# The first-layer FFN computed for the picked experts only, from gathered tiles of 256 slots

**Profiler page.** One profiled execution on the slowest core, in us unless ns is written; L12 is line 12 of the kernel. 1 busy time (PEld: TensorE's weight loads), 2 busy tenths in 40 slices (PEclk: granted clock), 3 DMA queues, 4 the chain that ended last, 5 costly groups with the idle time before them and its releaser, 6 DMA issues.

```text
span 1971.9 us, 37979 instructions
## 1 busy us (share of the span) xinstructions
PE 1587.0 (80%) x12094; PEld 1153.6 (58%) x12094; DVE 1480.8 (75%) x6699; ACT 1377.7 (70%) x2782; POOL 996.3 (51%) x897
## 2 busy tenths in 40 slices
PE   4699988988898898899898889765888888896343
PEld 3455555655556556656555555554777787884232
DVE  5224788977877888986886888789677768888674
ACT  2356877876876886885786687545798889895442
POOL 2352732642462472381363255223778777773663
PEclk9899999999998999998999999856899999995555
DMA  4231121121130120121112012001222222210111
GB/s 158 58 125 39 49 92 29 50 101 23 40 117 9 48 101 24 45 92 44 39 48 93 29 42 109 4 12 44 74 68 80 71 79 69 73 62 20 41 45 31
DMA packets 42920, 117.03 MB, mean 59 GB/s; under 512 B 7425, under 2 KB 16402, under 8 KB 41938
## 3 DMA queue, kind: packets, MB, share of 16 engines
q1 hardware_dynamic: 27312, 74.87, 11.6%
q0 software_dynamic: 12928, 38.55, 6.2%
q10 hardware_dynamic: 2482, 1.19, 0.2%
HBM read 102.00 MB, written 46.66 MB: 75 GB/s over the span
## 4 chain that ended last, share of the span: by engine, by line
PE 32%; DVE 23%; ACT 16%; issue 13%; POOL 12%; DMA 0%; DVEq 0%; ACTq 0%; POOLq 0%
DVE xr L1364 7%; DVE top L1357 6%; PE ps L808 5%; DVE mx L1332 4%; POOL hb L1631 3%; PE ps L936 3%; ACT e L1147 3%; PE ps L898 3%; PE ps L886 2%; POOL w L1732 2%; ACT L1147 2%; DVE e L1371 2%; PE ps L799 2%; POOL slots_x L1720 1%; PE ps L838 1%
## 5 line engine op out<-in xcount | busy, mean ns | idle before, releaser
L1631 POOL TENSOR_TENSOR hb<-hb,gate 128x512 f32<-128x512 f32 x240 | 309.4, 1299 | 241.3 <-ACT hb L1100 240.1
L1364 DVE MATCH_REPLACE8 xr<-top,xr 128x96 f32<-128x96 f32 (+6 forms) x1344 | 402.6, 307 | 0.0
L1357 DVE MAX8 top<-xr 128x8 f32<-128x96 f32 (+6 forms) x1344 | 355.9, 311 | 8.2 <-DVE att L1409 7.0
L808 PE MATMUL ps<-hb,w 128*128 128x512 f32 x544 | 280.8, 606 | 0.0
L1332 DVE TENSOR_REDUCE mx<-ps 128x2 f32<-128x512 f32 x256 | 163.8, 687 | 144.2 <-PE ps L886 140.1
L1769 POOL TENSOR_TENSOR q<-full,high 128x256 fp32r<-128x256 f32 x64 | 46.9, 733 | 374.8 <-ACT high L1202 369.6
L1100 ACT ACTIVATE hb<-ps,b 128x512 f32<-128x512 f32 x272 | 182.5, 683 | 64.7 <-PE ps L801 63.3
L1371 DVE SCALAR_TENSOR_TENSOR e<-xr,e 128x448 f32<-128x448 f32 (+1 forms) x164 | 144.4, 880 | 100.1 <-ACT e L1147 97.2
L799 PE MATMUL ps<-xhi,w1hi 128*128 128x512 f32 x272 | 175.4, 645 | 15.3 <-ACT hb L1100 8.0
L1147 ACT ACTIVATE e<-ps,nm 128x32 f32<-128x32 f32 (+7 forms) x512 | 150.0, 388 | 23.0 <-DVE xr L1364 21.9
L907 PE MATMUL ps<-ident,e 128*128 128x128 f32 x768 | 135.6, 306 | 29.4 <-DVE e L1371 21.4
(11 more groups left out here) (252 smaller groups left out, 4286.7 us busy)
## 6 DMA issues: line engine op xcount, KB each, us to landing
gate<-gates_t SPq DMA_DIRECT2D x120, 256.0 KB, 3.2
raw<-in_w_dram SPq DMA_DIRECT2D x1, 2176.0 KB, 14.4
w<-in_w_dram SPq DMA_DIRECT2D x1, 2176.0 KB, 17.7
xall<-in_x_dram SPq DMA_DIRECT2D x4, 512.0 KB, 7.1
out_dram<-xall SPq DMA_DIRECT2D x8, 256.0 KB, 2.3
slots_x<-g,idx POOLq DMA_INDIRECT x64
w<-slots_y,slots POOLq DMA_INDIRECT x64, 2.5
wq<-in_wq_dram ACTq DMA_DIRECT2D x2, 256.0 KB
```

The costliest lines, as they stand in the source:

```text
L808: nc.tensor.matmul(ACC, w2[:, t, :], hb[:, t % HB, :], start=(t == 0), stop=False).then_inc(down_done, 1)
L1357: nc.vector.max(top, src).then_inc(top_found, 1)
L1364: nc.vector.match_replace(rest, top, src, TAKEN).then_inc(top_taken, 1)
L1631: nc.gpsimd.tensor_tensor(h, h, gate[:, e % 4, :], ALU.mult).then_inc(gated, 1)
```

**Starting point.**

| | before |
|---|---|
| time, median of 2 runs (lowest, highest) | 1977.09 us (1976.68, 1977.49) |
| profiled execution, its span | 1973.77 us, 1971.9 us |
| PE busy | 1587.0 us, 80% |
| DVE (VectorE) busy | 1480.8 us, 75% |
| ACT (ScalarE) busy | 1377.7 us, 70% |
| POOL (GpSimd) busy | 996.3 us, 51% |
| DMA | 117.03 MB, mean 59 GB/s |
| chain that ended last | PE 32%, DVE 23%, ACT 16%, issue 13%, POOL 12% |

**Reference program.**

```python
x = L0_attn_x                                   # 16 sequences x 256 tokens x 128, float32
xn = layernorm(x)
s = L0_attn(xn)                                 # 16 heads of 8, one key/value head, softmax over 256 keys
# L0_ffn(xn): a shared expert 128 -> 512 -> 128 and 15 routed experts 128 -> 256 -> 128
w = softmax(xn @ gW + gb); topv, topi = top_k(w, 3)
ffn = shared(xn) + sum over the 3 picks of topv * expert[topi](xn) + xn      # exact Gelu
x = x + s * silu(ffn)
xn = layernorm(x)
s = L1_attn(xn)                                 # 16 heads, causal, the 32 largest scores of a row kept
g = silu(L1_ffn(xn))                            # 8 experts of 512, top 2
out = x + s * g
```

**Change tried.** The gates of all tokens are found in the prologue, and with them, for each group of two chunks, a list of 26 tiles: each holds 256 slots of one expert, and every token has one slot for each of its three picks. POOL scatters the normalised rows of a group to their slots in DRAM. An F stage now serves a group: 8 units for the shared expert (256 tokens, half of its hidden columns) and 26 for the list. A listed unit brings its rows and its expert's weights (770 columns, an indirect DMA by POOL), turns the rows on PE, multiplies in plain float32, and stores its rows in DRAM. In the X stage that follows, POOL gathers three rows a token, and VectorE adds them, times the gates, to the shared expert's result. The order is X0, F0, X1, then X, F, X for each group; one frame of X1 has a search, and all frames of the later groups. 31 rounds ride on F and X frames and 65 on G frames. VectorE does all selects; on X frames POOL did them before.

```diff
-HB = 6
+HB = 3
-FFN_FROM, FFN_FRAMES = 6, 26
+FFN_FROM, FFN_FRAMES = 7, 26
-POOL_SELECTS = "X"
+POOL_SELECTS = ""
...
-    for c in range(NCH):
-        if c == 0:
-            add("F", c, [list(range(TILES0))], False)
-            add("X", c, [list(range(PAIRS0))], False)
-            continue
-        if c == 1:
-            add("F", c, [list(range(F0_TILES))], False)
-            add("F", c, split_evenly(range(F0_TILES, TILES0), FRAMES_F1))
+    add("P", 0, [list(range(HG + 2))], False)
+    for g in range(NGRP):
+        if g == 0:
+            add("X", 0, [list(range(PAIRS0))], False)
+            add("F", 0, [list(range(UNITS))], False)
+            add("X", 1, [list(range(X1_PAIRS))], False)
+            add("X", 1, split_evenly(range(X1_PAIRS, PAIRS0), FRAMES_X1))
         else:
-            add("F", c, split_evenly(range(TILES0), FRAMES_F))
-        add("X", c, split_evenly(range(PAIRS0), FRAMES_X))
+            add("X", GROUP * g, split_evenly(range(PAIRS0), FRAMES_X))
+            add("F", g, split_evenly(range(UNITS), FRAMES_F))
+            add("X", GROUP * g + 1, split_evenly(range(PAIRS0), FRAMES_X))
...
-                    nc.tensor.matmul(o, w1hi[:, f], xhi[:, :], start=True, stop=False)
-                    nc.tensor.matmul(o, w1lo[:, f], xhi[:, :], start=False, stop=False)
-                    nc.tensor.matmul(o, w1hi[:, f], xlo[:, :], start=False, stop=True).then_inc(up_done, 1)
...
+                def turn_rows0(g, u):
+
+                    j = u - SH_UNITS
+                    T = LIST0 * g + j
+                    pe.wait_ge(xs0_in[T % RING0], 16 * (T // RING0 + 1))
+                    pe.wait_ge(act_done, UNITS * g + u - 1)
+                    for s in range(2):
+                        last = nc.tensor.transpose(ps[:, B_H0 + u % 2, s * P:(s + 1) * P], xs0[:, T % RING0, s, :],
+                                                   ident[:, :])
+                    last.then_inc(x0_turned, 1)
+
+                def up(g, u):
+                    kind, j, half = unit(u)
+                    if kind == "r":
+                        T = LIST0 * g + j
+                        pe.wait_ge(x0_taken, T + 1)
+                        pe.wait_ge(w0_in[T % RING0], 16 * (T // RING0 + 1))
+                        x, w = xst[:, T % 2, :], w0[:, T % RING0, 0:F_R]
...
+                    for i in range(2):
+                        last = nc.tensor.matmul(ps[:, B_H0 + u % 2, i * S0:(i + 1) * S0], w[:, i * P:(i + 1) * P], x,
+                                                start=True, stop=True)
+                    last.then_inc(up_done, 1)
...
+                    for s in range(2):
+                        o = ACC[:, s * P:(s + 1) * P]
+                        for i in range(2):
+                            if kind == "r":
+                                T = LIST0 * g + j
+                                w = w0[:, T % RING0, F_R + i * D:F_R + (i + 1) * D]
+                            else:
+                                w = w2s[:, 2 * half + i, :]
+                            last = nc.tensor.matmul(o, hb[:, U % HB, i * S0 + s * P:i * S0 + (s + 1) * P], w,
+                                                    start=(kind == "r" and i == 0), stop=(half == 1 and i == 1),
+                                                    skip_group_check=True)
+                    last.then_inc(down_done, 1)
...
                     for k, t in enumerate(fr.steps):
                         if fr.kind == "F":
                             gelu(c, t)
+                            if SH_UNITS <= t + 1 < UNITS:
+                                keep_rows0(c, t + 1)
+                            if t:
+                                take_rows0(c, t - 1)
...
+                def tail_sum(c):
+
+                    dve.wait_ge(y0_taken, Y_UNITS * (c // GROUP + 1))
+                    dve.wait_ge(g0_in, 16 * PICKS * CT * (c + 1))
...
+                    for k in range(PICKS):
+                        if k:
+                            dve.wait_ge(summed, CT * (PICKS * c + k))
+                        for t in range(CT):
+                            base = g0[:, t, :] if k else sh0[:, c % GROUP * CT + t, :]
+                            nc.vector.scalar_tensor_tensor(out=g0[:, t, :], in0=gy0[:, k, t, :],
+                                                           scalar=gk[:, c * CT + t, k:k + 1], in1=base,
+                                                           op0=ALU.mult, op1=ALU.add).then_inc(summed, 1)
...
-                def gate_tile(c, t):
-                    e = (t - T_SH) // 2
-                    pool.wait_ge(act_done, TILES0 * c + t + 1)
-                    pool.wait_ge(gate_in[e % 4], 16 * (GATES_OF[e % 4] * c + e // 4 + 1))
-                    h = hb[:, t % HB, :]
-                    nc.gpsimd.tensor_tensor(h, h, gate[:, e % 4, :], ALU.mult).then_inc(gated, 1)
+                def scatter0(t):
+
+                    if t % GT == 0 and t:
+                        pool.wait_ge(zfill0[t // GT], 16 * CLEARS0)
+                    for k in range(PICKS):
+                        nc.gpsimd.indirect_dma_start(
+                            X0[t // GT], bass.IndirectOffsetOnAxis(ap=idx0[:, t, k:k + 1], axis=0), sall[:, t, :], None
+                            ).then_inc(scat0, 16)
+
+                def bring_weights0(g, j):
+                    T = LIST0 * g + j
+                    if j == 0:
+                        pool.wait_ge(pv_done[0], COLS0 * (GROUP * g + 1))
+                    if T >= RING0:
+                        prior = T - RING0
+                        pool.wait_ge(down_done, UNITS * (prior // LIST0) + SH_UNITS + prior % LIST0 + 1)
+                    nc.gpsimd.indirect_dma_start(
+                        w0[:, T % RING0, :], None, A["w_r"],
+                        bass.IndirectOffsetOnAxis(ap=w0_of[:, g, j:j + 1], axis=0)).then_inc(w0_in[T % RING0], 16)
```

More of the change, by code:

```diff
@@ L28 @@
 TOPK = 32
-F_SH, F_R, NE0 = 512, 256, 15
+F_SH, F_R, NE0, PICKS = 512, 256, 15, 3
 T_SH = F_SH // P
-TILES0 = (F_SH + NE0 * F_R) // P
+GROUP = 2
+NGRP = NCH // GROUP
+GTOK = GROUP * CH
+GT = GROUP * CT
+S0 = 256
+LIST0 = (PICKS * GTOK + NE0 * (S0 - 1)) // S0
+NSLOT0 = LIST0 * S0
+W_R = F_R + 2 * D + 2
+SH_UNITS = 2 * GTOK // S0
+UNITS = SH_UNITS + LIST0
+Y_UNITS = SH_UNITS // 2 + LIST0
+RING0 = 4
+LIST0_C = 4 + 256 + LIST0 + 1
 NE1, F1 = 8, 512
@@ L154, in plan @@
     for fr in frames:
[L155 to L166, removed]
+        of_step = []
+        if fr.kind == "P":
+            of_step = list(enumerate(projections0(0)))
+        if fr.kind == "X":
+            c = fr.chunk
+            if c and c % GROUP == 0:
+                of_step += [(q, ("o0", c - 1, q)) for q in range(CT)]
+            if c:
+                of_step += chunk_end(c - 1)
+            if c == 1:
+                of_step += [(LN_PAIR + 1, ("qk1", 0)), (LN_PAIR + 2, ("qk1", 1))]
+        if fr.kind == "F":
+            c = GROUP * fr.chunk
+            of_step = [(u, ("o0", c, q)) for q, u in enumerate(O0_UNIT)]
+            of_step += list(zip(PROJ_UNITS, projections0(c + 1) + (projections0(c + 2) if c + 2 < NCH else [])))
+        for t, name in sorted(of_step, key=lambda a: a[0]):
             if t in fr.steps:
@@ new lines, in _ @@
+                dve.wait_ge(listed, 2)
+                v.reduce_sum(t_flat, over, AX_X).then_inc(listed, 1)
+                dve.wait_ge(listed, 3)
+                before_it = big0[:, 0:NGRP * 256].rearrange("p (g a b) -> p g a b", g=NGRP, b=16)
+                for g in range(NGRP):
+                    v.tensor_tensor(before_it[:, g], tiles0[:, g, :].unsqueeze(1).broadcast_to([P, 16, 16]), earlier,
+                                    ALU.mult).then_inc(listed, 1)
+                dve.wait_ge(listed, 3 + NGRP)
@@ new lines, in _ @@
+                dve.wait_ge(placed1, NGRP)
+                dve.wait_ge(route, 2)
+                v.tensor_tensor(place[:, :, :], place[:, :, :], mk[:, :, :], ALU.mult).then_inc(placed1, 1)
+                dve.wait_ge(placed1, NGRP + 1)
+                for t in range(NT):
+                    v.max(l8[:, t, :], place[:, t, :]).then_inc(lg_max, 1)
+                dve.wait_ge(lg_max, 2 * NT)
+                v.tensor_scalar(idx0[:, :, :], l8[:, :, 0:PICKS], -1.0, None, ALU.add).then_inc(placed1, 1)
@@ L607, in build @@
[L607 to L618 removed]
+        q0 = sb("q0", [P, GROUP, HG, CH], F32R)
@@ L715, in build, with unit, rows_before @@
         slot_at = {s: n for n, s in enumerate(slots0)}
-        GATES_OF = [sum(1 for e in range(NE0) if e % 4 == g) for g in range(4)]
+        def unit(u):
+            return ("s", u // 2, u % 2) if u < SH_UNITS else ("r", u - SH_UNITS, 1)
+        def rows_before(u):
+            return u // 2 if u < SH_UNITS else u - SH_UNITS // 2
         def bank_mine(pe, name):
@@ new lines, in down @@
+                def down(g, u):
+                    kind, j, half = unit(u)
+                    U = UNITS * g + u
+                    first = kind == "r" or half == 0
```

(78 more changed lines are left out.)

595 lines of the change are left out of this document (364 added, 231 removed).

**Effect.** New time over old: 1.1102, so slower.

| | before | after |
|---|---|---|
| time, median (lowest, highest), us | 1977.09 (1976.68, 1977.49) | 2192.73 (2185.21, 2200.25) |
| profiled execution, span, us | 1971.9 | 2198.5 |
| PE / VectorE / ScalarE / POOL busy, us | 1587.0 / 1480.8 / 1377.7 / 996.3 | 1574.9 / 1475.6 / 1309.2 / 895.7 |
| DMA moved, MB | 117.03 | 162.76 |
| PE's granted clock, share of full | 0.894 | 0.783 |

The change makes the kernel slower by 11.0% (ratio 1.1102, 95% interval 1.1064 to 1.1141).

A forecast was written before the change was run, and what follows sets the result against it. The prediction took VectorE's second-layer searches to set the pace; savings of 65 us against +85 for later searches, +35 for VectorE's added work and +10 for F frames gave +65, near 2040 us, range 1950 to 2115.

The forecast's parts named there:

- The first searched frame: Start of the searches, behind longer prologue, projections, X0, 34 units and 15 pairs: from about 220 to 305 us, +85 us.
- An FFN unit without search: FFN unit as a serial chain of up, two short Gelus, copy and handovers: 2.7 us against a tile's 2.0.
- the F stage without search: The 34 units ahead of the first search, entered as 92 us in the estimate of its 305 us start.
- Fewer POOL operations beside VectorE: POOL's gating removed from beside VectorE: a saving of 15 us.
- The 23 rounds that moved to G frames: Some 23 searching frames move to plain G frames at some 15.4 us each, about 2 us gained each: -50 us.
- A round was also put at 14 us of VectorE: Second-layer searches: some 14 us of VectorE per round, over 96 rounds, said to set the pace.
- the X frames were left at 53 us a stage: X stages before the change: about 53 of some 158 us per chunk; X0 after also entered at 53.
- 35 us in all for VectorE: VectorE takes over the POOL selects and the sums of three picks: +35 us.
- the 18 F frames take some 18 to 20 us each instead of 17.3: Searching F frames, with ScalarE's search work in the units' queue: +10 to +45 us, entered as +10.
- 46 searching F frames: Searching F frames before the change, said to fall from 46 to 18.

**Why the prediction was wrong.**

**The direction was right, the size was not.** Forecast were 2040 us in a range of 1950 to 2115; measured were 2192.73. Of +216 us, +63 had been forecast.

**What held.** The first searched frame was put 85 us later than before, at about 305 us; VectorE's first maxima of the search are done at 311.8 us against 209.5, 102 us later. An FFN unit without search was put at 2.7 us and takes 2.8, and the F stage without search at 92 and takes 94. Fewer POOL operations beside VectorE were to save 15 us. VectorE's selects of 448 columns do take 703 ns in the mean in F1, against 1358 ns in F2 before, beside the gating; over all 164 selects of before the means are worth 23 us. The search's other operations did not change.

**What erred the other way.** The 23 rounds that moved to G frames were priced there at 15.4 us each, a gain of 50 us. The G part grew by 289 us, 12.6 us a round, so at 17.3 us before the gain was about 108. The 15.4 was read from a stretch that reaches into the last six frames, which are long in both kernels (133 us of span from 1839 us before and from 2065 us after). A round was also put at 14 us of VectorE, a sum over instructions whose records overlap; six rounds in plain G frames take 70.8 us, 11.8 each. These errors hid part of the others, which together are larger than the miss of 153 us.

**The step that failed first: the X frames were left at 53 us a stage, plus 35 us in all for VectorE.** The seven X stages with rounds took 400 us before and 553 after. Of these 153 us, VectorE works 55 more and is idle for 98 more. The gathered rows must land before the sum of the picks, and the zero fills of two X stages and of the next group's slots, 11.8 MB by the sizes in the kernel, were issued 2 us ahead of the gathers. VectorE, which also runs the search, stood still for 23.0, 22.7 and 10.0 us. With the fills made to wait for the gather the kernel took 2150.96 us, 42 us less. The Trainium skill, on its page "DMA: Bandwidth & Descriptors", section "Issuing engines are not separate DMA queues", holds that DMAs issued by different engines run on the same DMA engines and interleave; this run agrees, since only the fills' time of issue was changed. VectorE did not go on with a ready round meanwhile: the maxima that it started at 596.4 us, right behind the sum, read rows that it had itself finished at 568.5. That is in line with the page "TensorE: Matmul & The Clock Gate" of the Trainium skill, whose table of specifications calls VectorE's queue strictly first in, first out.

**The second step that failed: "the 18 F frames take some 18 to 20 us each instead of 17.3".** They take 23.3 (419 us for 18), 108 us more than at 17.3, where the sum had +10. Six rounds were to add 16 to 28 us to the 92 of an F stage; they add 45 to its 94. The search's work, put in the same queues as the units, overlaps little with them. With twelve rounds in each F stage the kernel took 2218.48 us, 26 us more than with six, and each added round cost 12.7 us, more than the 11.6 us it cost in G. The forecast also had 46 searching F frames before the change; there were 40.

**Why halving the work saved nothing.** A round of the search alone takes about 11.8 us. Take 11.8 us for each of the 40 rounds from the 747 us of the F stages before, and 275 us are left: that was the FFN's real price, since the rest of it ran beside the search. The same sum after is 513 less 18 x 11.8, 301 us. So half of the tiles have gone and the FFN costs 26 us more. It fell short on two sides. A unit takes 2.8 us where a tile took 1.7, for the same number of multiplications. In the F stage without search PE is busy for 87.7 of 94 us against 56.5 of 58, so most of that is PE's own time: the turning of the rows, the same products in smaller matmuls, and twelve projections where six were. The rest are waits in the loop up, Gelu, copy of the turned rows, next up, which runs over PE and ScalarE in turn. With the turning and its copy left out the kernel took 2138.40 us, 54 us less; with half of the up-projection left out (and the late fills) 2117.72, 33 us less than 2150.96. And part of what was removed had been hidden: in a searched F stage before, half of the chain that ended last ran through VectorE (48.5 of 97 us), which had the rounds to do in any case.

**The main cause, stated outright.** VectorE's work did not change (1480.8 us before, 1475.6 after), and its idle time went from 491 to 723 us, 110 of the 232 more in the F stages, 95 in the X stages, 18 in the G part and 9 in the prologue. The change took work away from beside the search, and put in front of VectorE's work the unit's loop in the F stages and the gather in the X stages. By the price of a stage without its rounds, as above, of the 227 us more of span 160 are the X stages, 26 the F stages, 23 the prologue and 18 the G part. Of the X stages' share 42 us are shown to be the fills' hold on the gather. Three more parts were measured, each alone and on the kernel with the late fills: the head outputs that moved there (left out: 2136.17) account for up to 15 us, ScalarE's table loads (2141.77), which the kernel before had in its F stages, for up to 9, and moving the finishing of three chunks back to the F stages gave 6 (2144.70). Whether they add up was not tried.

**What stays open.** Some 90 us of the X stages are not settled by a run. The rows show two things beside each other. VectorE has more to do there (59.9 us in X4 against 42.7 in the X5 of before, by the sums of the picks, the selects that POOL did and the finishing), and PE's granted clock is lower: its mean is 0.68 to 0.84 of full in X1 to X7, between the levels of 1.2 and 2.4 GHz, against 0.89 to 0.97 before. The trace leans to the first. In the four X stages that have no wait for a gather, 63 us longer together than before, VectorE's part of the chain that ended last grew from 69 to 133 us and PE's from 115 to 129, while ScalarE's fell from 24 to 9. With the late fills the mean clock of X3 and X5 rose from 0.74 and 0.71 to 0.81 and 0.84, so there the low clock came in part from the wait. No run gave the selects back to POOL, and none held the clock fixed.

**What to carry to other kernels.**

Price a stage by what it adds to the stage that it overlaps with, and not by its own length: before halving work, subtract the bottleneck engine's time in that stage, and see what is left to win (here 275 of 747 us). When dense work is replaced by gathered work, count the hand-overs of one unit in a loop and the time of its smaller matmuls; both together made a unit of equal arithmetic take 2.8 us for 1.7. A bulk fill issued without a wait runs as far ahead as its queue lets it; give it a wait behind the small transfers that the bottleneck engine will ask for.

**What the runs showed of the hardware that was not expected.**

Twelve gathers of 128 rows, the last issued at 246.25 us, had landed at 279.80 us in X1, 33 us later, while fills were under way; with the late fills, the last gather of X3 was issued at 543.00 us, and the sum began at 554.38 without a wait.

An operation of VectorE with two inputs took 1358 ns in the mean beside POOL's gating, and 703 and 660 ns without it, at the same shape of 128x448; the maxima and replacements of the search took 311 and 307 ns before, 312 and 308 after. That the gating was the reason is the reading that fits; no run put it back alone.

PE was as busy as before, 1574.9 us against 1587.0, although the FFN's matmuls fell from 506 to 343 us: matmuls common to both kernels took longer (the transposes of the search 354 ns in the mean against 306) as the granted clock fell from 0.894 to 0.783. And with half of the up-projection left out, two F stages that had run at a clock of 0.93 and 0.95 ran at 0.85 and 0.87 and became no shorter.
